# Statistics gathered in steps, small inputs in one DMA, and idle products in three portions before a fused convolution block

### What is the reference?

```python
# x: (8, 64, 256, 256) float32; P = 4, HID = 256
def _gn(v, G=32, eps=1e-5):              # group norm, 2 channels a group
    g = v.reshape(B_, G, C_ // G, H_, W_)
    m = jnp.mean(g, axis=(2, 3, 4), keepdims=True)
    s = jnp.var(g, axis=(2, 3, 4), keepdims=True)
    return ((g - m) / jnp.sqrt(s + eps)).reshape(v.shape)

def _L0_conv_ref(x, w1, b1, w2, b2, cweight):
    h = gelu(einsum('bchw,oc->bohw', x, w1) + b1)        # 64 -> 256
    y = einsum('bchw,oc->bohw', h, w2) + b2              # 256 -> 64
    # 4x4 patches, per channel: rfft2, times cweight, irfft2
    ...
    return y

x = x + _L0_conv_ref(_gn(x), ...)
```

### What was edited?

- The eight small inputs lie in one array with 128 rows and come in one DMA.
- The last x comes in pieces of two, one and one chunks instead of two and two: 18 pieces.
- At chunks 32 and 48 the statistics so far are condensed into one triple (count, mean, count times variance), so that the last aggregate runs over 16 chunks and one triple.
- The two halves and the two channels of a group are joined by one aggregate over four members, after two copies and a shuffle.
- ScalarE makes only the rounded part of w1; VectorE makes the rest in one instruction, after the first chunk is cut.
- The first product of the chunk goes term by term over both halves of the hidden channels and waits for the operands of each term.
- The 16 idle products become 7 after the 15th piece has landed, 7 after the last piece and 5 after the mean.

```diff
-LOADS = [(c, 4) for c in range(0, CHUNKS - 4, 4)] + [(c, 2) for c in range(CHUNKS - 4, CHUNKS, 2)]
-WARM = 16
+PARTS = (HID, KH * C, KH, 1, SEL, CL, P, POS)
+TRIPLE = 3
+HALF_CHUNK = STAT // TRIPLE
+MARKS = (32, 48)
+
+PIECES = [4] * 15 + [2, 1, 1]
+LOADS = [(sum(PIECES[:n]), chunks) for n, chunks in enumerate(PIECES)]
+WARM = (7, 7, 5)
...
-            pool.wait_ge(w1_scaled, 1)
-            nc.gpsimd.tensor_tensor(w1lo[:], w1scaled[:], w1hi[:].bitcast(F32), ALU.subtract).then_inc(w1_cut, 1)
-
...
-            for dst, src in ((cw, cwt), (beta, betas), (alpha, alphas), (sel, sels)):
-                act.dma_start(dst[:], src).then_inc(filter_in, 16)
-            for dst, src in ((w1, w1t), (w2, w2t), (b1, b1t), (b2, b2t)):
-                act.dma_start(dst[:], src).then_inc(weights_in, 16)
+            act.dma_start(small[:], smalls).then_inc(small_in, 16)
...
-            act.wait_ge(weights_in, 16 * WEIGHT_LOADS)
             act.wait_ge(rstd_ready, 1)
-            nc.scalar.activation(w1hi[:], w1[:], ACT.Copy, scale=rstd[:, 0:1])
-            nc.scalar.activation(w1scaled[:], w1[:], ACT.Copy, scale=rstd[:, 0:1]).then_inc(w1_scaled, 1)
+            nc.scalar.activation(w1hi[:], w1, ACT.Copy, scale=rstd[:, 0:1]).then_inc(w1hi_ready, 1)
...
+            def gather(out, first, chunks):
+
+                behind = HALF_CHUNK * (first + chunks)
+                from_ = HALF_CHUNK * first - (1 if first else 0)
+                dve.drain()
+                V.bn_aggr(out, stats[:, from_:behind].rearrange("p u s -> p (u s)"))
+                dve.drain()
+
+            def condense(first, mark):
+
+                gather(early[:], first, mark - first)
+                triple = stats[:, HALF_CHUNK * mark - 1]
+                V.memset(triple[:, 0:1], mark * CW)
+                V.tensor_copy(triple[:, 1:2], early[:, 0:1])
+                V.tensor_scalar(triple[:, 2:3], early[:, 1:2], mark * CW, None, ALU.mult)
+
             def moments():
-                def join(out, one, two, scale):
...
+                gather(members[:, 0, 1:], MARKS[-1], CHUNKS - MARKS[-1])
+                V.tensor_copy(members[0:C, 1], members[C:P, 0])
+                V.tensor_copy(members[C:P, 1], members[0:C, 0])
                 dve.drain()
-                V.bn_aggr(mv[:], stats[:].rearrange("p u s -> p (u s)"))
+                V.stream_shuffle(members[:, NI:], members[:, 0:NI], [m ^ 1 for m in range(32)])
                 dve.drain()
...
+                V.bn_aggr(group[:], members[:].rearrange("p u s -> p (u s)"))
                 dve.drain()
...
+                V.tensor_scalar(var[:], group[:, 1:2], EPS, None, ALU.add).then_inc(var_ready, 1)
+                V.tensor_scalar(nmean[:], group[:, 0:1], -1.0, None, ALU.mult).then_inc(nmean_ready, 1)
...
             for piece, (first, chunks) in enumerate(LOADS):
+                if first in MARKS:
+                    condense(max((0, *(m for m in MARKS if m < first))), first)
...
             moments()
-            for c in range(RING):
+            stage(0)
+
+            dve.wait_ge(w1hi_ready, 1)
+            V.scalar_tensor_tensor(w1lo[:], w1, rstd[:], w1hi[:].bitcast(F32),
+                                   ALU.mult, ALU.subtract).then_inc(w1_cut, 1)
+            for c in range(1, RING):
                 stage(c)
...
+            def first_mm1():
+
+
+                pe.wait_ge(hi_ready, 1)
+                pe.wait_ge(w1hi_ready, 1)
+                for t, (w, v) in enumerate(TERMS):
+                    if v is xlo:
+                        pe.wait_ge(staged, 1)
+                    if w is w1lo:
+                        pe.wait_ge(w1_cut, 1)
+                    for k in range(KH):
+                        last = term(0, k, t, w, v)
+                        if t == len(TERMS) - 1:
+                            last.then_inc(mm1_done, 1)
...
+            def idle(products):
+                for _ in range(products):
+                    T.matmul(hps[0:C, 0, 0, 0:P], wconv[:, 0], wconv[:, 1:3].rearrange("p l c -> p (l c)"),
+                             start=True, stop=True)
+
             pe.wait_ge(wconv_ready, 1)
+            long_load = PIECES.index(2) - 1
+            pe.wait_ge(x_in[long_load % IN_FLIGHT], 16 * (long_load // IN_FLIGHT + 1))
+            idle(WARM[0])
+
             last_load = len(LOADS) - 1
             pe.wait_ge(x_in[last_load % IN_FLIGHT], 16 * (last_load // IN_FLIGHT + 1))
-            for _ in range(WARM):
-                T.matmul(hps[0:C, 0, 0, 0:P], wconv[:, 0], wconv[:, 1:3].rearrange("p l c -> p (l c)"), start=True, stop=True)
-
-            pe.wait_ge(weights_in, 16 * WEIGHT_LOADS)
-            pe.wait_ge(w1_cut, 1)
-            for k in range(KH):
-                mm1(0, k)
+            idle(WARM[1])
+
+            pe.wait_ge(nmean_ready, 1)
+            idle(WARM[2])
+            first_mm1()
```

More of the change, by code:

```diff
@@ L38 @@
 SEL = CH * 2
-FILTER_LOADS = 4
-WEIGHT_LOADS = 4
-LOADS = [(c, 4) for c in range(0, CHUNKS - 4, 4)] + [(c, 2) for c in range(CHUNKS - 4, CHUNKS, 2)]
-WARM = 16
+PARTS = (HID, KH * C, KH, 1, SEL, CL, P, POS)
[5 more added lines that the diff above has]
+WARM = (7, 7, 5)
 RING = 3
@@ L71, in selections, with program @@
     return np.stack([(ch == a) & (p == b) for a in range(CH) for b in range(2)], axis=1)
-def program(nc, x, xo, w1t, b1t, w2t, b2t, cwt, alphas, betas, sels, out):
+def program(nc, x, xo, smalls, out):
     ctx = ExitStack()
@@ L96, in program @@
         wconv = sb("wconv", [P, CL, C])
-        w1 = sb("w1", [P, HID])
-        w1scaled = sb("w1scaled", [P, HID])
+        small = sb("small", [P, sum(PARTS)])
         w1hi = sb("w1hi", [P, HID], F32R)
         w1lo = sb("w1lo", [P, HID], F32R)
[L101 to L106, removed]
-        scaled = sb("scaled", [CH * FREQS, CL, POS])
[L108 to L112, removed]
+        scaled = sb("scaled", [CH * FREQS, CL, POS])
+        stats = sb("stats", [P, CHUNKS * HALF_CHUNK, TRIPLE])
+        members = sb("members", [P, NI * 2, TRIPLE])
         group = sb("group", [P, 2])
-        dist = sb("dist", [P, 1])
+        early = sb("early", [P, 2])
         nmean = sb("nmean", [P, 1])
@@ L119, in program @@
         spare = sb("spare", [P, 1])
+        ends = [sum(PARTS[:n + 1]) for n in range(len(PARTS))]
+        w1, w2, b1, b2, sel, cw, alpha, beta = (small[:, e - n:e] for e, n in zip(ends, PARTS))
+        w2 = w2.rearrange("p (k c) -> p k c", k=KH)
+        cw, alpha, beta = (t[0:CH * FREQS] for t in (cw, alpha, beta))
         hps = ps("hps", [P, KH, NI, CW])
@@ L123, in program @@
         zps = ps("zps", [P, NI, CW])
-        filter_in = sem("filter_in")
-        weights_in = sem("weights_in")
+        small_in = sem("small_in")
         x_in = [sem(f"x_in{n}") for n in range(IN_FLIGHT)]
@@ L136, in program @@
         nhalf_ready = sem("nhalf_ready")
-        w1_scaled = sem("w1_scaled")
+        w1hi_ready = sem("w1hi_ready")
         w1_cut = sem("w1_cut")
@@ L206, in _ @@
         def _(pool):
-            pool.wait_ge(filter_in, 16 * FILTER_LOADS)
-            nc.gpsimd.tensor_tensor(scaled[:], cw[:].unsqueeze(2).broadcast_to([CH * FREQS, CL, POS]),
-                                    beta[:].unsqueeze(1).broadcast_to([CH * FREQS, CL, POS]),
+            pool.wait_ge(small_in, 16)
+            nc.gpsimd.tensor_tensor(scaled[:], cw.unsqueeze(2).broadcast_to([CH * FREQS, CL, POS]),
+                                    beta.unsqueeze(1).broadcast_to([CH * FREQS, CL, POS]),
                                     ALU.mult).then_inc(scaled_ready, 1)
@@ L235, in copy_y @@
                                      bias=b2[:, 0:1]).then_inc(ycopied, 1)
-            for dst, src in ((cw, cwt), (beta, betas), (alpha, alphas), (sel, sels)):
-                act.dma_start(dst[:], src).then_inc(filter_in, 16)
-            for dst, src in ((w1, w1t), (w2, w2t), (b1, b1t), (b2, b2t)):
-                act.dma_start(dst[:], src).then_inc(weights_in, 16)
+            act.dma_start(small[:], smalls).then_inc(small_in, 16)
             act.wait_ge(nhalf_ready, 1)
             nc.scalar.activation(spare[:], nhalf[:], ACT.Gelu)
-            act.wait_ge(filter_in, 16 * FILTER_LOADS)
+            act.wait_ge(small_in, 16)
             act.wait_ge(taps_ready, 1)
@@ L267, in _ @@
             V = nc.vector
-            def moments():
-                def join(out, one, two, scale):
[L272 to L276, removed]
+            def gather(out, first, chunks):
[4 more added lines that the diff above has]
+                dve.drain()
@@ L278, in moments @@
                 dve.drain()
-                V.bn_aggr(mv[:], stats[:].rearrange("p u s -> p (u s)"))
+                V.stream_shuffle(members[:, NI:], members[:, 0:NI], [m ^ 1 for m in range(32)])
                 dve.drain()
-                V.tensor_copy(other[0:C], mv[C:P])
-                V.tensor_copy(other[C:P], mv[0:C])
+                V.bn_aggr(group[:], members[:].rearrange("p u s -> p (u s)"))
                 dve.drain()
```

(74 more changed lines are left out.)

### What does the profiler show before the change?

The page is one execution under the profiler, slowest core; times in us unless marked ns, Lnnn a source line. Parts: engine busy times, 40 slices in busy tenths (PEclk is TensorE's granted clock), DMA queues, the critical chain, the costliest instruction groups (busy, mean ns, idle before and its releaser), DMA issues.

```text
span 331.4 us, 5546 instructions; the slowest of 8 cores (328.9 to 331.4 us)
## 1 busy us (share of the span) xinstructions
PE 264.9 (80%) x2338; PEld 134.0 (40%) x2338; DVE 215.1 (65%) x303; ACT 185.0 (56%) x200; POOL 3.2 (1%) x7
## 2 busy tenths in 40 slices
PE   0020000789999999999999999999999999999982
PEld 0000000654445554444444555544444445545552
DVE  0687788835655666666666666666666666666564
ACT  1020000157877667777776677777777767766640
POOL 0010000110000000000000000000000000000000
PEclk9999999959999999999999999999999999999998
DMA  7999999500000144792195229512931492158118
GB/s 173 310 338 328 330 334 303 196 0 2 0 0 3 65 127 129 176 295 103 65 197 215 83 74 197 192 65 74 242 131 65 93 274 80 63 109 276 63 71 311
DMA packets 12888, 50.95 MB, mean 154 GB/s; under 512 B 2016, under 2 KB 2368, under 8 KB 10944
## 3 DMA queue, kind: packets, MB, share of 16 engines
q1 hardware_dynamic: 11808, 50.34, 49.3%
q10 hardware_dynamic: 1056, 0.27, 0.4%
HBM read 33.82 MB, written 16.78 MB: 153 GB/s over the span
## 4 chain that ended last, share of the span: by engine, by line
PE 76%; DMA 17%; DVE 2%; issue 1%; DVEq 0%; POOLq 0%; POOL 0%; ACT 0%
PE yps L366 36%; PE hps L355 32%; DMA image<-x 17%; PE zps L387 8%; DVE image L317 1%; DVE mv L279 1%; PE hps L387 0%; POOLq L76 0%; DVE image L309 0%; POOL rstd L215 0%; ACT ysb L234 0%; DVE stats L327 0%; DVEq L76 0%; DVE image L320 0%; DVEq L278 0%
## 5 line engine op out<-in xcount | busy, mean ns | idle before, releaser
L225 ACT ACTIVATE hid<-hps,b 128x1024 f32<-128x1024 f32 x128 | 136.0, 1112 | 44.4 <-PE hps L355 44.4
L309 DVE STREAM_TRANSPOSE image<-ysb 128x512 f32<-128x512 f32 x64 | 68.5, 1070 | 86.6 <-ACT ysb L234 86.6
L366 PE MATMUL yps<-hid,w 128*64 128x512 f32 x512 | 123.9, 605 | 0.0
L355 PE MATMUL hps<-xhi,w1hi 64*128 64x512 f32 x256 | 58.6, 453 | 2.8 <-POOL w1lo L218 2.7
L234 ACT ACTIVATE ysb<-yps,b 128x512 f32<-128x512 f32 x64 | 44.1, 690 | 29.4 <-PE yps L366 29.4
L366 PEld LDWEIGHTS yps<-hid,w 128*64 128x64 f32 x512 | 31.2, 136 | 60.0 <-issue 59.4
L327 DVE BATCH_NORM_STATS2 stats<-image 128x6 f32<-128x512 f32 x64 | 39.6, 681 | 19.4 <-DMA image<-x 19.4
L355 PE MATMUL hps<-xlo,w1hi 64*128 64x512 f32 x256 | 51.9, 401 | 0.0
L355 PE MATMUL hps<-xhi,w1lo 64*128 64x512 f32 x256 | 51.0, 394 | 0.0
L303 DVE SCALAR_TENSOR_TENSOR xlo<-image,nmean,xhi 128x512 fp32r<-128x512 f32 x64 | 48.1, 752 | 2.3
L355 PEld LDWEIGHTS hps<-xhi,w1hi 64*128 64x128 f32 x256 | 24.4, 187 | 40.1 <-DVE xlo L303 27.6
(11 more groups left out here) (33 smaller groups left out, 22.8 us busy)
## 6 DMA issues: line engine op xcount, KB each, us to landing
image<-x SPq DMA_DIRECT2D x15, 1024.0 KB, 12.8
image<-xo SPq DMA_DIRECT2D x24, 512.0 KB, 10.1
out<-image SPq DMA_DIRECT2D x23, 512.0 KB, 3.6
sums<-xo SPq DMA_DIRECT2D x8, 512.0 KB, 10.7
out<-sums SPq DMA_DIRECT2D x8, 512.0 KB, 4.1
image<-x SPq DMA_DIRECT2D x2, 512.0 KB, 11.3
out<-image SPq DMA_DIRECT2D x2, 256.0 KB, 3.8
w<-w1t ACTq DMA_DIRECT2D x1, 128.0 KB, 17.8
```

The source lines that it names most:

```text
L225: nc.scalar.activation(hid[:, c % 2, k], hps[:, k], ACT.Gelu, bias=b1[:, k:k + 1]).then_inc(gelu_done, 1)
L309: V.transpose(turned(c), ysb[:, c % 2]).then_inc(transposed, 1)
L355: last = T.matmul(hps[:, k, i], w[rows, k * P:(k + 1) * P], v[rows, c % RING], start=t == 0, stop=t == len(terms) - 1)
L366: last = T.matmul(yps[i * C:(i + 1) * C, c % 2], w2[:, k], hid[:, c % 2, k, i], start=k == 0, stop=k == KH - 1)
```

### What were the times without the change?

| | before |
| --- | --- |
| time, median of 3 (lowest to highest) | 334.1 us (332.89 to 335.1) |
| the profiled execution: time; span of its slowest core | 333.14 us; 331.4 us |
| spans of the 8 cores | 328.9 to 331.4 us |
| PE / DVE / ACT / POOL busy | 264.9 / 215.1 / 185.0 / 3.2 us |
| chain that ended last | PE 76%, DMA 17%, DVE 2% |
| x loaded | 15 DMAs of 1024 KB, 2 of 512 KB |

### Faster or slower?

The edit saved 1.4% of the run time.

| | before | after |
| --- | --- | --- |
| time, median (lowest to highest) | 333.85 us (332.89 to 335.1) | 329.36 us (328.6 to 330.03) |
| ratio, 95% interval | | 0.9863 (0.9823 to 0.9903) |
| profiled execution; span of its slowest core | 333.14; 331.4 us | 329.35; 327.6 us |
| mean span of the 8 cores | 329.8 us | 326.6 us |

The kernel is 1.4% faster: 4.5 us by the medians, 3.8 us between the two profiled executions, 3.2 us in their mean span.

A forecast was written before the change was run, and what follows sets the result against it. Every microsecond of the seam was taken to be on the path, since TensorE's later work is the same: 2.9 + 1.3 + 0.7 = 4.9 us won, so 329.2 us, between 326.8 and 331.6.

The forecast's parts named there:

- the shorter gathering of the statistics: Seam, from the last chunks' statistics to the variance: 5.34 us before, 2.45 us after, so 2.9 us won.
- The aggregate: Last aggregate of the statistics: 99 numbers instead of 384, some 0.55 us with a fixed part instead of 1.89 us.
- The other 0.65 us of this term: Statistics after the last x landed: one chunk left, half of 1.29 us, so 0.65 us.
- the small DMA and the shorter last loads: Loading of the inputs and the last x: priced at nothing either way.
- The first product: From the variance to the first product: 3.39 us before, some 2.1 us after, so 1.3 us sooner.
- this price, 5.87/16 = 0.37 us: Cost of each idle product; the last five take 1.84 us from the mean's arrival.
- The clock: Idle products up to the first product may keep the clock up: 0.6 to 2 us, taken as 0.7 us.

### Why was the prediction right, and which terms were mis-sized?

**The main cause is the shorter gathering of the statistics.** The prediction gave it 2.9 us of the 4.9 us that it forecast. Put alone into the kernel before, it gave a time of 0.9897 (0.9864 to 0.9930), where the whole change gave 0.9863; taken out of the changed kernel alone, it left 1.0006 (0.9986 to 1.0026), nothing of the gain. From the end of the last statistics to GpSimd's power for 1/sqrt(var), which needs the variance, it takes 2.02 us instead of 4.36 us (means of the 8 cores): 2.34 us won, where the prediction, without the share of the last chunk, had 2.25. The aggregate was priced by its size, 99 numbers of 384; it took 0.60 us against an estimate of 0.55.

**The other 0.65 us of this term came out near for another reason.** The prediction gave them to one chunk that is left after the last landing in place of two, and priced the small DMA and the shorter last loads at nothing. The last statistics did end 0.82 us sooner (58.52 instead of 59.34 us), so that the whole term won 3.2 us. But 0.58 us of it is that the last x landed sooner (57.40 instead of 57.98 us), and only 0.23 us that the statistics ended sooner after that (1.13 instead of 1.36 us): on seven cores VectorE was still at earlier chunks when the last one came. Two kernels on a second chip that differ in the loads and the joined input, among other things, stand likewise 0.67 us apart in the landing and 0.88 us in the end of the statistics. But four other kernels with the new loads landed it at 57.58 to 57.99 us on the first chip, and no run changed the loads or the input alone; so which of them lands x sooner, and how much of it is scatter between executions, stays open.

**The first product was said to come 1.3 us sooner after the variance; it was 1.1 us in the mean and 0.6 us on the slowest core.** The prediction had the last five idle products, at 0.37 us each, end some 2.1 us after the variance. The step that failed is this price, 5.87/16 = 0.37 us. That was a mean over two clocks. Of the 32 matmuls of the 16 idle products before the change (each product is two) the first 21 started 0.21 us apart and the others 0.11 us apart, so the price was 0.43 us at first and 0.22 us at last. Their durations show the same step (min, median, max ns):

```profile
L400 PE MATMUL hps<-wconv x7: 421/421/421, 60.6 to 61.9; 128*64 128x128 f32 x7
...
L400 PE MATMUL hps<-wconv x5: 272/273/273, 63.8 to 64.3; 128*64 128x128 f32 x5
```

The columns of the profile say 1.00 for the granted clock at both times, since its first record of the clock is at 63.15 us; the durations tell the truth. After the change 12 idle products in a row took 5.26 us, 0.44 us each, nearly all at half pace, and held back the first product by some 0.9 us on the slowest core (the rounded part of w1 was ready at 62.12 us, the product started at 63.17, and where nothing held it, it came 0.15 us after w1). On the two cores where the clock rose already at 57 us, w1 released the first product, 1.54 us after the power, against 2.44 us on the slowest core.

**The clock was priced at 0.7 us; it was between nothing and 1.7 us, by the core.** Before the change TensorE rested 2.0 to 3.6 us ahead of the first product. Two cores kept the full clock through this pause, and their second layer began 4.07 us after the first product; on the two slowest it fell and stayed at 0.50 (1.2 of 2.4 GHz) until some 73.3 us, and there it was 5.80 us. After the change all eight keep it, at 4.54 us. The 0.47 us between 4.07 and 4.54 is the price of the new order of the first product: going term by term over both halves, the first half is complete later. With w1 cut as before and the old order in the changed kernel it was 4.08 us on the cores at full clock. So the new way of w1 wins 1.0 us in the wait (2.00 against 3.04 us) and gives 0.5 us back; undone, it cost 0.5% by the ratios (0.9915 instead of 0.9863, with intervals that overlap), and on three cores the clock fell as well.

**These terms do not add up one by one, because the clock joins them.** A pause of TensorE ahead of the first product costs its length and, on some cores, half the speed of the next few microseconds: before the change six of eight cores lost the clock there. The gathering alone won 2.3 us of its own and 0.9 us of clock, because it closed the pause from 2.75 to 0.49 us on the slowest core; the prediction put the clock down to the idle products. With all idle products moved out of the seam (from the last landing of x to the first product) to some 15 to 22 us, the changed kernel took 0.9952 of the time before, so they are needed there; the first of the three portions is not: without it the time was 0.9826.

The Trainium skill, page "TensorE: Matmul & The Clock Gate", section "What's actually happening", says that throttled is the default state and that activity releases it. The traces agree: the matmuls of the idle products took 421 ns each first and 273 ns later, against a column that says 1.00 all along.

**What the prediction did not have: the end became 1.2 us longer (5.67 instead of 4.48 us from VectorE's last addition to the end of the span, means).** After the change the last stores end in a tail on every core: for 1.1 to 2.3 us no more than two DMA packets are under way, at 24 to 25 GB/s, where the last full stretch moved 381. With 18 fetches of instructions, of 16 KB each, in the execution that tail was 0.5 us at most and the end took 3.80 to 4.82 us; with 19 the tail was 1.1 to 2.3 us and the end took 4.80 to 6.11 us, over 64 cores of eight profiled executions. In one of these, the changed kernel with four idle products fewer, both kinds occurred: 4.39 and 4.66 us on two cores against 5.37 to 5.79 us on six. Without the first portion of idle products, which makes TensorE's program shorter, all cores had 18 and the end took 4.35 us (on a second chip, where the kernel before with the new gathering alone, with 18 as well, had 4.02). So the collision of the 19th fetch with the last stores is shown to go with the loss; that it comes of one engine's turn being taken is argued from the rate, as the trace does not name the engine. The Trainium skill, page "Runtime: NRT & Kernel Launch", section "Instruction fetch mechanics", says that instructions come in blocks of 16 KiB and that crossing a boundary is mostly hidden. The size agrees with the trace; hidden it was not here, at 1.2 us.

**The sum.** To the start of the second layer 4.6 us were won in the mean (0.82 + 2.34 + 1.09 + 0.39), against 4.9 predicted; 1.2 us were lost at the end. That leaves 3.2 us in the mean span, 3.8 us on the slowest core of the profiled executions and 4.5 us by the medians. The slowest core won more than the mean in part because it was one of those with the clock at half until 73 us; what makes up the rest, from 3.8 to 4.5 us, no trace shows. That 329.36 us falls so near to the 329.2 us predicted is partly luck: the end was missed by 1.2 us, the earlier landing stood at nothing in the sum, and by the profiled executions alone the gain was 3.8 us.

### What carries over to other kernels?

Where one stage must end before the next can start, do ahead whatever can be done by parts (here 48 of 64 chunks' statistics were condensed while DMA was awaited), and look at the clock in TensorE's pause there as well as at the pause's length: it may fall, on some cores only. A smaller last load wins its share only where the engine that takes it in is not still behind with the loads ahead of it. An idle product's price is read from durations early and late in its row, not from the mean, and not from the clock's column ahead of its first record. After any change of a program's length compare the number of instruction fetches and the rate of DMA in the last microseconds.

### What did the runs show of the hardware that was not expected?

- Ahead of its first record of the clock (63.15 us on the slowest core before) the profile's column shows 1.00 while matmuls of the same shape take 421 ns, and 273 ns after it.
- The same program keeps the clock on some cores and loses it on others: before the change two of 8 cores kept it through pauses of 2.85 and 3.18 us, and a third lost it with a pause of 2.0 us.
- A 19th fetch of instructions in the last stores goes with a tail of 1.1 to 2.3 us at the rate of one DMA engine, against 0.5 us at most with 18 fetches; the end of the kernel took 5.67 instead of 4.48 us.
- With the idle products at 15 to 22 us and none in the seam, the clock rose 7.5 to 9.1 us after the first product on six cores and 3 us after it on two.
